# Second edge pass of a graph network on one core: channels by part, the dot part formed from input times harmonics on GpSimd

## The chip, the cores and the metric

The kernel runs on one core of a Trainium2 chip, in one launch. The metric is the device time of the launch in microseconds, as the median of several runs. 392 tiles of 128 rows (50000 nodes and edges, padded to 50176) pass through every stage.

## The reference, cut to what matters

Four graph layers follow each other, each with a residual and a layer norm. The change is in the third one (`_L2_gnn_ref`), in its messages:

```python
s = node_feats[:, :MUL]                       # MUL = 32
v = node_feats[:, MUL:].reshape(-1, MUL, 3)   # channel-major: 3 components of one channel side by side
xs = s @ W_up0 / f32(MUL) ** 0.5
xv = jnp.einsum('nmc,mk->nkc', v, W_up1) / f32(MUL) ** 0.5
ss, vv = xs[senders], xv[senders]
m0 = w[:, 0] * ss
m1 = w[:, 1][:, :, None] * ss[:, :, None] * Y1[:, None, :]
m2 = w[:, 2][:, :, None] * vv
m3 = w[:, 3] * (jnp.einsum('emc,ec->em', vv, Y1) / SQ3)
```

The messages are summed by receiver and mixed by `W_out0` and `W_out1`. `m3`, the dot of the gathered vector part with the direction `Y1` of the edge, is the dot part. It is linear in v, so mixing over channels and multiplying by `Y1` can change places.

## The kernel before

The stages follow one after the other, each a block of its own in which every engine has its own program and they meet through semaphores. The second edge pass (L1614 to L1786) works in 98 chunks of 512 edges; a tile is 128 channels by 512 edges, in float32. Edges are sorted by receiver, so the sum by receiver is a scan along the free axis with a mask. Its programs, for chunk k:

- GpSimd (L1624): four indirect DMAs gather the sender rows into `gat`, a ring of four chunks (helper `pool_gather`, recorded at L354). It waits only for `pe_t`: the chunk that used the slot has been transposed.
- SyncE: loads `h2s` (hidden layer of the radial network, L1636), `brd` (harmonics, one row of four broadcast to 32 partitions each, L1639) and the residual rows (L1647). `load` waits for `x_c` (L1758 of two chunks back) and `pe_s`.
- TensorE: `early` transposes the gathered rows into `ps[0]` (L1663) one chunk ahead; `late` multiplies by `w_vv` into `vv[slot]` (L1685), by the last radial weights (L1692, two halves), by `w_ss` (L1697), and then adds the dot part into `vv[slot]` with `w_dot` (L1701), for which it waits for `x_b`; last the 16 output matmuls of the chunk before (L1673, L1675).
- ScalarE: copies the transposed rows to `xin[slot]` (L1716), adds the biases of the radial weights (`wA` L1730, `wB` L1735), and issues the store (L1722).
- VectorE, per chunk: residual add of two chunks back (L1783), `vy = vv * brd` (L1749, signals `x_b`), `ss * wA` (L1755), times `brd` (L1758), scan A (L1764), `vv * wB` (L1770), scan B (L1773).

`slot` is the chunk's parity. The order on each engine is that in which its program is written; `hold` is a semaphore increment in front of an instruction. Before the change `vy` is formed from `vv`, the product of L1685, which lies in PSUM; the channels of a node lie as in the reference (three components of a channel side by side), and `w_vv` and `w_outA`/`w_outB` turn this into 32 scalar channels and three blocks of 32, one per component, and back.

Of the kernel before, what the change touches and what calls it, by code (L numbers as in the profile page):

```python
# [14 lines left out]
D = 128  # L15
N = 50000
TILES = 392
NP = TILES * P
# [32 lines left out]
RING = 4  # L51
# [36 lines left out]
def written_out(step):  # L88

    for k in range(C):  # L90
        step(Chunk(k // RING, k % RING))
# [69 lines left out]
def build(nc, a, out):  # L161
    with ExitStack() as ctx:
# [170 lines left out]
        def link(eng, sig, ins):  # L333

            ins.then_inc(sig.sem, 1)
            sig.base += 1
            eng.wait_ge(sig.sem, sig.base)


        def hold(eng, name):  # L340

            eng.sem_inc(turn[name], 1)  # L342
# [15 lines left out]
        def pool_gather(pool, c, table, index, width, freed, per=1, whole=False):  # L358

            pool_ready(pool, c, freed, per)  # L360
            for t in range(TPC):
                gather_tile(pool, c, t, table if whole else table[0:NP + (index is src_i), :], index, width)
# [240 lines left out]
        with nc.Block() as block:  # L603
# [26 lines left out]
            @block.vector  # L630
            def _(dve):
                dve.wait_ge(loaded.sem, l_base + 64)
                link(dve, dve_link, dve.tensor_tensor(m_f, cur, prv, ALU.is_equal))
                link(dve, x_a, dve.tensor_copy(m_u, m_f))
                link(dve, dve_link, dve.memset(o_f, 1.0))
                link(dve, dve_link, dve.memset(z_f, 0.0))

                link(dve, dve_link, dve.tensor_tensor_scan(c_f, m_f, o_f, 0.0, ALU.mult, ALU.add))
                link(dve, dve_link, dve.tensor_tensor_scan(q_f, m_f, z_f, 1.0, ALU.mult, ALU.add))
                link(dve, dve_link, dve.tensor_copy(sml[:, 0, 0:1], c_f[:, TILES - 1:TILES]))  # L640
                link(dve, x_b, dve.tensor_copy(sml[:, 0, 1:2], q_f[:, TILES - 1:TILES]))
                dve.wait_ge(pe_t.sem, 1)
                link(dve, dve_link, dve.tensor_copy(crow[:, 0:256], ps[0][0:1, 0:256]))
                link(dve, dve_link, dve.memset(crow[:, 256:257], 0.0))
                link(dve, x_b, dve.tensor_tensor_scan(crow[:, 257:385], crow[:, 128:256], crow[:, 0:128], 0.0,
                                                      ALU.mult, ALU.add))
                dve.wait_ge(pe_t.sem, 2)
                link(dve, dve_link, dve.tensor_copy(sml[:, 0, 2:3], ps[1][:, 0:1]))
                link(dve, x_b, dve.scalar_tensor_tensor(out=c_f, in0=q_f, scalar=sml[:, 0, 2:3], in1=c_f,
                                                        op0=ALU.mult, op1=ALU.add))  # L650

                link(dve, dve_link, dve.tensor_tensor(e_f, cur, nxt, ALU.not_equal))
                link(dve, dve_link, dve.tensor_scalar(z_f, cur, float(N), None, ALU.is_lt))
                link(dve, x_a, dve.tensor_tensor(e_f, e_f, z_f, ALU.mult))
                dve.wait_ge(act_link.sem, 1)
                link(dve, x_a, dve.reciprocal(s_f, c_f))

                link(dve, dve_link, dve.tensor_copy(part[0], c_f))
                link(dve, dve_link, dve.tensor_tensor(c_f, c_f, part[0], ALU.subtract))
                link(dve, dve_link, dve.tensor_copy(part[1], c_f))  # L660
                link(dve, dve_link, dve.tensor_tensor(c_f, c_f, part[1], ALU.subtract))
                link(dve, x_a, dve.tensor_copy(part[2], c_f))

                link(dve, dve_link, dve.tensor_tensor(b9[:, 6 * D:7 * D], b9[:, 6 * D:7 * D], bcast[0:9, 1, :], ALU.add))
                for j in range(3):
                    link(dve, dve_link, dve.tensor_copy(b9p, b9))
                    link(dve, dve_link, dve.tensor_tensor(b9, b9, b9p, ALU.subtract))
                    sel = w["third"][:, j:j + 1]
                    if j == 0:
                        link(dve, dve_link, dve.tensor_scalar(b9r, b9p, sel, None, ALU.mult))  # L670
                    else:
                        link(dve, dve_link, dve.scalar_tensor_tensor(out=b9r, in0=b9p, scalar=sel, in1=b9r,
                                                                     op0=ALU.mult, op1=ALU.add))
                link(dve, dve_link, dve.tensor_copy(bias9[:], b9r.rearrange("p (r d) -> p r d", d=D)))
                link(dve, dve_link, dve.tensor_copy(ones9[:], w["leads"][:]))
                link(dve, dve_link, dve.tensor_scalar(czero[:], bcast[:, 2:2 + L1, :], 0.0, None, ALU.max))

                dve.wait_ge(loaded.sem, l_base + 16 * 11)
                link(dve, dve_link, dve.tensor_copy(blocks[:, 2, 0:3, :], blocks[:, 2, 0:3, :].bitcast(I32)))
                link(dve, x_b, dve.tensor_copy(blocks[0:8, 2, 3, :], blocks[0:8, 2, 3, :].bitcast(I32)))  # L680
                dve.wait_ge(pe_t.sem, 3)
                for q, t in enumerate((ndst, ends, src_i)):
                    link(dve, dve_link, dve.tensor_copy(t[:], ps[2 + q][:, 0:TILES]))
# [929 lines left out]

        def big(i):  # L1614
            return lrg[:, i * CW:(i + 1) * CW]
        wA, wB, vy = (big(i) for i in range(3))
        vv = [ps[7], ps[1]]
        x2r = [big(9 + i) for i in range(RING)]
        sA = [big(5), big(6)]
# [1 line left out]
        with nc.Block() as block:  # L1621
            @block.gpsimd
            def _(pool):
                written_out(lambda c: pool_gather(pool, c, t_res[0:2 * NP, :], pos2_i, D, pe_t, whole=True))  # L1624

            @block.sync
            def _(sp):
                def load(c):
                    k, slot, n = c.k, c.slot, c.round
                    if not early_chunk(k):  # L1630
                        sp.wait_ge(x_c.sem, x_c.at(k - 1))
                        hold(sp, "sp")
                        sp.wait_ge(pe_s.sem, pe_s.at(2 * (k - 1)))
                        hold(sp, "sp")
                    for h in range(2):
                        sp.dma_start(h2s[64 * h:64 * h + 64, slot, :], r_h2[:, bass.ds(k * CW, CW)])\  # L1636
                          .then_inc(ld[slot].sem, 16)
                    for c in range(4):
                        sp.dma_start(brd[32 * c:32 * c + 32, slot, :],  # L1639
                                     r_y[c, bass.ds(k * CW, CW)].partition_broadcast(32)).then_inc(ld[slot].sem, 16)  # L1640

                def load_rows(c):
                    k = c.k
                    if not early_chunk(k, RING):
                        sp.wait_ge(added.sem, added.at(k - RING + 1))
                        hold(sp, "sp")
                    sp.dma_start(tiles(x2r[c.lap]), rows_of(t_x2e, k)).then_inc(rows_in[c.lap].sem, 16)  # L1647

                def load_both(c):
                    load_rows(c)  # L1650
                    load(c)
                paced(sp, load_both)

            @block.tensor
            def _(pe):
# [23 lines left out]
                def late(c):  # L1679
                    k, slot, n = c.k, c.slot, c.round  # L1680
                    pe.wait_ge(act_x.sem, act_x.at(k + 1))
                    if not early_chunk(k):
                        pe.wait_ge(x_d.sem, x_d.at(k - 1))
                    hold(pe, "pe")
                    pe.matmul(vv[slot][:], w["w_vv"][:], xin[:, slot, :], start=True, stop=True,  # L1685
                              skip_group_check=True).then_inc(x_a.sem, 1)
                    wait_loads(pe, slot, n, 6)
                    if not first(k):
# [5 lines left out]
                    if not first(k):  # L1694
# [3 lines left out]

                    pe.wait_ge(x_b.sem, x_b.at(k + 1))
                    hold(pe, "pe")  # L1700
                    pe.matmul(vv[slot][:], w["w_dot"][:], vy, start=False, stop=True,  # L1701
                              skip_group_check=True).then_inc(zeroed.sem, 1)
                    if not first(k):
                        out_rows(c.before)
# [4 lines left out]
            def _(act):  # L1709
                def early(c):  # L1710
                    k, slot, n = c.k, c.slot, c.round
                    act.wait_ge(pe_t.sem, pe_t.at(k + 1))
                    if not early_chunk(k):
                        act.wait_ge(x_a.sem, x_a.at(2 * (k - 1)))
                    hold(act, "act")
                    act.activation(xin[:, slot, :], ps[0][:], ACT.Copy).then_inc(act_x.sem, 1)  # L1716

# [23 lines left out]
            def _(dve):  # L1741
                def step(c):
                    k, slot, n = c.k, c.slot, c.round
                    wait_loads(dve, slot, n, 6)
                    dve.wait_ge(x_a.sem, x_a.at(2 * k + 1))
                    if not first(k):
                        dve.wait_ge(zeroed.sem, zeroed.at(k))
                    hold(dve, "dve")
                    dve.tensor_tensor(vy, vv[slot][:], brd[:, slot, :], ALU.mult).then_inc(x_b.sem, 1)  # L1749
                    dve.wait_ge(x_a.sem, x_a.at(2 * k + 2))  # L1750
                    dve.wait_ge(dve_d.sem, dve_d.at(2 * k + 1))
                    if not first(k):
# [486 lines left out]
```

## Time and profile before

| | us |
|---|---|
| median of 3 runs | 6478.27 |
| lowest, highest | 6473.31, 6479.79 |
| the profiled execution | 6480.68 |
| its span | 6479.1 |

The rows are from one profiled execution; all their times are counted from the start of its span. PE is TensorE, PEld its weight loads, DVE VectorE, ACT ScalarE, POOL GpSimd, SP SyncE; SPq is the queue of SyncE. A share of the whole span mixes stages with different limits, so a change in one stage is read from that stage's own stretch. "Idle before, releaser" is the time for which an engine stood still in front of a group, and what ended it.

### The profile page before, as it was taken

What the parts mean: (1) busy time and instruction counts of PE and PEld (TensorE: products, weight loads), DVE (VectorE), ACT (ScalarE), POOL (GpSimd) and SP (SyncE); (2) the same over time, 40 slices, a digit from 0 to 9 for tenths busy, and PEclk for the clock granted to TensorE, in tenths of its full rate; (3) what the DMA queues carried; (4) which work ended last, traced back from release to release, by engine and by line L of the source; (5) the groups of instructions that cost most, each with busy time, mean ns of one, the idle gap of its engine ahead of it and who ended that gap; (6) DMA issues with size and microseconds to landing.
All of it is one profiled execution on the core that took longest, in us unless ns stands there. A gap on an engine that the chain in (4) does not pass through costs nothing. (4 is left out here: it accounts for less than half of the span.)

```text
span 6479.1 us, 116332 instructions
## 1 busy us (share of the span) xinstructions
PE 4299.1 (66%) x18623; PEld 2880.1 (44%) x18623; DVE 4866.7 (75%) x13184; ACT 3131.8 (48%) x7268; POOL 4019.9 (62%) x3943
## 2 busy tenths in 40 slices
PE   1999100099989997887888788879998677710000
PEld 0777000056656665555555566645554455510000
DVE  3999655488867776887888888878887766647777
ACT  0444333333345554443444677742224888834444
POOL 1776666477766655775765555555553888875554
PEclk9999555555555555555555777789998978755555
DMA  4666799944457876776777889866665666656665
GB/s 128 176 176 173 197 223 203 189 99 102 102 149 195 196 195 165 197 198 162 198 195 185 278 303 303 304 200 197 196 196 139 125 119 120 119 117 180 182 181 160
DMA packets 1122431, 1169.20 MB, mean 180 GB/s; under 512 B 149233, under 2 KB 826965, under 8 KB 1121886
## 3 DMA queue, kind: packets, MB, share of 16 engines
q1 hardware_dynamic: 490756, 613.96, 31.9%
q0 software_dynamic: 169344, 257.55, 22.0%
q10 hardware_dynamic: 462208, 296.52, 14.8%
q14 instruction: 104, 0.85, 0.0%
q8 instruction: 19, 0.31, 0.0%
HBM read 764.54 MB, written 417.01 MB: 182 GB/s over the span
## 5 line engine op out<-in xcount | busy, mean ns | idle before, releaser
L354 POOL DMA_INDIRECT gat<-t_h,pos_i x1176 | 1129.3, 960 | 601.2 <-issue 305.7
L1201 PE MATMUL ps<-gcn_w,scn 128*128 128x128 f32 x3136 | 1186.6, 481 | 116.4 <-DVE scn L1331 106.3
L1201 PEld LDWEIGHTS ps<-gcn_w,scn 128*128 128x128 f32 x3136 | 786.5, 307 | 342.0 <-issue 190.3
L1825 POOL DMA_INDIRECT t_acc<-dev,sidx x392 | 616.4, 1572 | 223.0 <-issue 95.9
L1269 ACT ACTIVATE res<-ps,ndst 128x128 f32<-128x128 f32 x1568 | 448.6, 370 | 510.6 <-PE ps L1203 510.4
L354 POOL DMA_INDIRECT gat<-t_x,dpt_i x392 | 370.1, 944 | 333.2 <-DVE lrg L1565 201.9
L354 POOL DMA_INDIRECT gat<-t_res,endp_i x392 | 369.8, 943 | 327.0 <-ACT ps L2135 227.3
L354 POOL DMA_INDIRECT gat<-t_res,pos_i x392 | 369.8, 943 | 295.1 <-PE ps L1663 168.9
L1331 DVE TENSOR_TENSOR_SCAN scn<-mask,scn,ps 128x512 f32<-128x512 f32 (+1 forms) x388 | 495.5, 1277 | 72.6 <-DVE ps L1327 69.9
L354 POOL DMA_INDIRECT gat<-t_agg,endp_i x392 | 379.8, 969 | 240.1 <-issue 109.4
L354 POOL DMA_INDIRECT gat<-t_x1e,src_i x392 | 401.1, 1023 | 150.6 <-issue 119.2
L1179 PE MATMUL ps<-ident,sml 128*4 128x128 f32 x196 | 57.5, 396 | 648.6 <-DVE pos_i L1309 648.3
L354 POOL DMA_INDIRECT gat<-in_x,src_i x392 | 378.7, 966 | 124.7 <-issue 109.5
L1203 PE MATMUL ps<-bias,sq 9*128 9x128 bf16 x1568 | 437.8, 279 | 0.0
L1342 DVE TENSOR_TENSOR dev<-res,czero 128x512 f32<-128x512 f32 x392 | 269.4, 687 | 187.5 <-ACT res L1269 186.5
L1467 PE MATMUL ps<-ident,lrg 128*128 128x128 f32 x1568 | 311.5, 364 | 114.1 <-DVE tmp L1542 95.9
L1183 PE MATMUL ps<-ident,gat 128*128 128x128 f32 x1176 | 321.3, 427 | 45.8 <-DMA gat<-t_h,pos_i 45.8
L1347 DVE TENSOR_TENSOR dev<-dev,ends 128x512 f32<-128x512 f32 x392 | 273.8, 699 | 92.2 <-DVE dev L1342 88.5
L1250 ACT ACTIVATE dev<-dev 128x512 f32<-128x512 f32 x392 | 247.2, 631 | 171.3 <-DVE dev L1347 170.0
L1241 ACT ACTIVATE ps<-ps,aff 128x512 f32<-128x512 f32 x294 | 220.2, 749 | 208.9 <-ACT res L1269 116.9
L933 DVE TENSOR_SCALAR lrg<-lrg 128x256 bf16<-128x256 bf16 x1568 | 319.5, 295 | 0.0
L1467 PEld LDWEIGHTS ps<-ident,lrg 128*128 128x128 f32 x1568 | 250.0, 189 | 149.4 <-issue 141.7
(283 smaller groups left out, 10836.3 us busy)
## 6 DMA issues: line engine op xcount, KB each, us to landing
t_h<-res ACTq DMA_DIRECT2D x392, 256.0 KB
lrg<-t_h SPq DMA_DIRECT2D x392, 256.0 KB
t_acc<-zer SPq DMA_DIRECT2D x294, 256.0 KB
brd<-r_ns SPq DMA_DIRECT2D x294, 256.0 KB
lrg<-t_acc SPq DMA_DIRECT2D x294, 256.0 KB
lrg<-e_src SPq DMA_DIRECT2D x196, 256.0 KB
t_res<-dev ACTq DMA_DIRECT2D x196, 256.0 KB
lrg<-t_res SPq DMA_DIRECT2D x196, 256.0 KB
```

What stands on the lines that cost most here:

```text
L354: pool.indirect_dma_start(gat[:, c.lap, t, 0:width], None, table, bass.IndirectOffsetOnAxis(ap=index[:, at:at + 1], axis=0))\
L933: dve.tensor_scalar(hot[:, slot, t, q, :], iota_b, key_f[:, q, bass.ds(k * TPC + t, 1)], None, ALU.is_equal).then_inc(x_i.sem, 1)
L1183: mm = pe.transpose(ps[slot][:, t * P:(t + 1) * P], rows_in, ident[:])
L1201: pe.matmul(ps[4 + slot][:, t * P:(t + 1) * P], scn[:, slot, t * P:(t + 1) * P], gcn_w[:, l, :], start=True, stop=False)
L1203: mm = pe.matmul(ps[4 + slot][:, t * P:(t + 1) * P], sq9[:, slot, t * P:(t + 1) * P], bias9[:, l, :], start=False, stop=True)
L1250: act.activation(dev[:, slot, 1, :], dev[:, slot, 0, :], ACT.Square).then_inc(act_q.sem, 1)
L1269: op = act.activation(res[:, slot, t, 0:D], ps[4 + slot][:, t * P:(t + 1) * P], ACT.Relu, scale=ndst[:, bass.ds(k * TPC + t, 1)])
L1331: dve.tensor_tensor_scan(scn[:, slot, :], mask[:, bass.ds(k * CW, CW)], ps[slot][:], 0.0 if first(k) else scn[:, 1 - slot, CW - 1:CW], ALU ...
L1342: dve.tensor_tensor(tiles(dev[:, slot, 0, :]), res[:, slot, :, 0:D], czero[:, l:l + 1, :].to_broadcast([P, TPC, D]), ALU.subtract)\
L1347: dve.tensor_tensor(tiles(dev[:, slot, 0, :]), tiles(dev[:, slot, 0, :]), ends[:, bass.ds(k * TPC, TPC)].unsqueeze(2).to_broadcast([P, TPC ...
L1467: mm = pe.transpose(ps[l][:, t * P:(t + 1) * P], hin[:, slot, l, t, :], ident[:])
L1825: pool.indirect_dma_start(t_acc[lane], bass.IndirectOffsetOnAxis(ap=sidx[:, at:at + 1], axis=0), summed_rows[:, k % RING, t, :], None, com ...
```

## The change

The host permutes the 128 channels of the node features (`by_part`): first the 32 scalar channels, then three blocks of 32, one per component. Every weight and bias that touches these channels is permuted with them, and the output is permuted back on the host. `w_vv`, `w_outA` and `w_outB` so become block diagonal. The product with the harmonics is now taken of the input, `vy = xin * brd`, both in SBUF, and `w_dot` holds `up1` in each of three blocks, so that one matmul mixes the channels and sums the components. `w_dot` is scaled by 3^-0.5 once, by one new VectorE instruction in the setup. The product moves from VectorE to GpSimd, where it stands behind the gathers of two chunks later; `vy` gets two buffers. ScalarE's copy into `xin` and SyncE's load of `brd` wait for `x_b` too, since GpSimd now reads both. On VectorE L1749 and its waits go.

```diff
@@ setup, VectorE @@
                 link(dve, dve_link, dve.tensor_copy(ones9[:], w["leads"][:]))
+                link(dve, dve_link, dve.tensor_scalar(w["w_dot"][:], w["w_dot"][:], 3.0 ** -0.5, None, ALU.mult))
                 link(dve, dve_link, dve.tensor_scalar(czero[:], bcast[:, 2:2 + L1, :], 0.0, None, ALU.max))
@@ second edge pass @@
-        wA, wB, vy = (big(i) for i in range(3))
+        wA, wB = big(0), big(1)
+        vy = [big(2), big(3)]
...
-                written_out(lambda c: pool_gather(pool, c, t_res[0:2 * NP, :], pos2_i, D, pe_t, whole=True))
+                def along(c):
+                    k, slot, n = c.k, c.slot, c.round
+                    wait_loads(pool, slot, n, 6)
+                    pool.wait_ge(act_x.sem, act_x.at(k + 1))
+                    if not early_chunk(k):
+                        pool.wait_ge(zeroed.sem, zeroed.at(k - 1))
+                    hold(pool, "pool")
+                    pool.tensor_tensor(vy[slot], xin[:, slot, :], brd[:, slot, :], ALU.mult).then_inc(x_b.sem, 1)
+
+                for k in range(C + 2):
+                    if k < C:
+                        pool_gather(pool, Chunk(k // RING, k % RING), t_res[0:2 * NP, :], pos2_i, D, pe_t, whole=True)
+                    if k >= 2:
+                        along(Chunk((k - 2) // RING, (k - 2) % RING))
...
                         sp.wait_ge(x_c.sem, x_c.at(k - 1))
+                        hold(sp, "sp")
+                        sp.wait_ge(x_b.sem, x_b.at(k - 1))
                         hold(sp, "sp")
...
-                    pe.matmul(vv[slot][:], w["w_vv"][:], xin[:, slot, :], start=True, stop=True,
+                    pe.matmul(vv[slot][:], w["w_vv"][:], xin[:, slot, :], start=True, stop=False,
                               skip_group_check=True).then_inc(x_a.sem, 1)
...
                     pe.wait_ge(x_b.sem, x_b.at(k + 1))
                     hold(pe, "pe")
-                    pe.matmul(vv[slot][:], w["w_dot"][:], vy, start=False, stop=True,
+                    pe.matmul(vv[slot][:], w["w_dot"][:], vy[slot], start=False, stop=True,
                               skip_group_check=True).then_inc(zeroed.sem, 1)
...
                     if not early_chunk(k):
                         act.wait_ge(x_a.sem, x_a.at(2 * (k - 1)))
+                        act.wait_ge(x_b.sem, x_b.at(k - 1))
...
-                    dve.wait_ge(x_a.sem, x_a.at(2 * k + 1))
-                    if not first(k):
-                        dve.wait_ge(zeroed.sem, zeroed.at(k))
-                    hold(dve, "dve")
-                    dve.tensor_tensor(vy, vv[slot][:], brd[:, slot, :], ALU.mult).then_inc(x_b.sem, 1)
@@ host @@
+    by_part = np.concatenate([np.arange(32)] + [np.arange(32 + c, D, 3) for c in range(3)])
...
-        w_vv[32 + c:D:3, b:b + 32] = up1
-        w_outA[b:b + 32, 32 + c:D:3] = o1[0:32]
-        w_outB[b:b + 32, 32 + c:D:3] = o1[32:64]
-        w_dot[np.arange(b, b + 32), np.arange(32)] = 3.0 ** -0.5
+        w_vv[b:b + 32, b:b + 32] = up1
+        w_outA[b:b + 32, b:b + 32] = o1[0:32]
+        w_outB[b:b + 32, b:b + 32] = o1[32:64]
+        w_dot[b:b + 32, 0:32] = up1
```

## Rows read from the trace of the kernel before

**Rows 1.** The page: busy time, share of the span and instructions of each engine.
```profile
PE 4299.1 (66%) x18623; PEld 2880.1 (44%) x18623; DVE 4866.7 (75%) x13184; ACT 3131.8 (48%) x7268; POOL 4019.9 (62%) x3943
```

**Rows 2.** Windows: stretch, busy time per engine, granted clock, DMA share, GB/s.
```profile
4600.00:4700.00 100.00, 94.23 (x451) 52.32 (x450) 86.35 (x106) 27.96 (x45) 56.10 (x61) 1.00 0.69 196
4800.00:4900.00 100.00, 94.32 (x452) 52.41 (x451) 86.54 (x105) 27.95 (x45) 56.34 (x60) 1.00 0.69 197
```

**Rows 3.** One line's instructions, L1755: duration ns min/median/max, first and last start.
```profile
L1755 DVE TENSOR_TENSOR ps<-ps,lrg x98: 686/696/700, 4291.8 to 4939.4; 128x512 f32<-128x512 f32 x98
```

**Rows 4.** Timeline of VectorE over one chunk: start, us, operation, idle before it.
```profile
4605.31 0.70 DVE L1755 TENSOR_TENSOR ps<-ps,lrg 128x512 f32<-128x512 f32 x1 [0.32 <-PE ps L1697]
4606.16 0.70 DVE L1758 TENSOR_TENSOR ps<-ps,brd 128x512 f32<-128x512 f32 x1
4607.12 1.28 DVE L1764 TENSOR_TENSOR_SCAN lrg<-mask,lrg,ps 128x512 f32<-128x512 f32 x1 [0.26 <-DVE ps L1758]
4608.64 0.70 DVE L1770 TENSOR_TENSOR ps<-ps,lrg 128x512 f32<-128x512 f32 x1 [0.24 <-DVE lrg L1764]
4609.49 1.28 DVE L1773 TENSOR_TENSOR_SCAN lrg<-mask,lrg,ps 128x512 f32<-128x512 f32 x1
4610.69 0.67 DVE L1783 SCALAR_TENSOR_TENSOR res<-ps,lrg 128x512 f32<-128x512 f32 x1
4611.27 0.68 DVE L1749 TENSOR_TENSOR lrg<-ps,brd 128x512 f32<-128x512 f32 x1
4611.86 0.69 DVE L1755 TENSOR_TENSOR ps<-ps,lrg 128x512 f32<-128x512 f32 x1
```

**Rows 5.** Timeline of the same chunk, other engines: loads, copy, two dot matmuls.
```profile
4601.65 2.06 SPq L1639 DMA_DIRECT2D brd<-r_y  x4
...
4602.23 0.60 ACT L1716 ACTIVATE xin<-ps 128x512 f32<-128x512 f32 x1 [3.70 <-PE ps L1663]
...
4605.14 1.10 PE L1701 MATMUL ps<-lrg,w_w_dot 128*128 128x512 f32 x2 [0.15 <-DVE lrg L1749]
...
4612.09 0.67 PE L1701 MATMUL ps<-lrg,w_w_dot 128*128 128x512 f32 x1 [0.66 <-DVE lrg L1749]
```

**Rows 6.** Waits from 4300 to 4930 us: us in total, times, longest.
```profile
POOL gat L354 <- PE ps L1663: 168.9, 85, 2.3
...
PE ps L1701 <- DVE lrg L1749: 36.6, 92, 0.8
...
DVE ps L1755 <- PE ps L1697: 12.9, 45, 0.3
```

**Rows 7.** Timeline of GpSimd, two unblocked gathers, each of one tile.
```profile
4337.51 0.94 POOL L354 DMA_INDIRECT gat<-t_res,pos_i  x1 [0.30 <-issue]
4338.75 0.94 POOL L354 DMA_INDIRECT gat<-t_res,pos_i  x1 [0.30 <-issue]
```

**Rows 8.** Timeline, start of the stage: first and thirteenth gather, first dot matmul.
```profile
4275.05 0.95 POOL L354 DMA_INDIRECT gat<-t_res,pos_i  x1 [32.23 <-POOLq L1422]
...
4290.04 0.95 POOL L354 DMA_INDIRECT gat<-t_res,pos_i  x1 [0.30 <-issue]
...
4291.44 1.02 PE L1701 MATMUL ps<-lrg,w_w_dot 128*128 128x512 f32 x2
```

**Rows 9.** Timeline of GpSimd at start-up: its plain operations, one behind the other.
```profile
1.13 0.20 POOL L386 MEMSET ident<- 128x128 f32 x1
1.27 0.20 POOL L386 MEMSET below<- 128x128 f32 x1
...
1.60 0.51 POOL L386 MEMSET zer<- 128x512 f32 x1
2.06 0.52 POOL L386 MEMSET one<- 1x512 f32 x1
...
3.02 0.29 POOL L391 TENSOR_SCALAR_AFFINE_SELECT ident<-ident 128x128 f32<-128x128 f32 x1 [0.16 <-POOL idx L387]
3.26 0.29 POOL L391 TENSOR_SCALAR_AFFINE_SELECT below<-below 128x128 f32<-128x128 f32 x1
```

**Rows 10.** One line's instructions, L676: the VectorE operation beside the new one.
```profile
L676 DVE TENSOR_SCALAR czero<-bcast x1: 426/426/426, 65.9 to 65.9; 128x512 f32<-128x512 f32 x1
```

More of the change, by code:

```diff
@@ L2185 @@
     dst = edges(g["dst"], NP - 1)
+    by_part = np.concatenate([np.arange(32)] + [np.arange(32 + c, D, 3) for c in range(3)])
     x = np.zeros((ROWS, D), f32)
-    x[:N] = g["x"]
+    x[:N] = g["x"][:, by_part]
     up0, up1 = g["L2_gnn_W_up0"], g["L2_gnn_W_up1"]
@@ L2212 @@
         "edge_rows": edges(g["edge_attr_64"], 0),
-        "pool_wT": np.ascontiguousarray(g["L0_gnn_pool_w"].T), "lin_wT": np.ascontiguousarray(g["L0_gnn_lin_w"].T),
-        "pool_b": g["L0_gnn_pool_b"][:, None], "lin1_w": g["L1_gnn_lin1_w"],
-        "bias_rows": np.concatenate([g["L0_gnn_lin_b"][None], g["L0_gnn_bias"][None], g["L1_gnn_bs"]]),
-        "rows": np.concatenate([g["L1_gnn_bs"], g["L1_gnn_lin1_b"][None], g["L3_gnn_b2"][None],
-                                g["L0_gnn_lin_b"][None]]),
+        "pool_wT": np.ascontiguousarray(g["L0_gnn_pool_w"].T[by_part]),
+        "lin_wT": np.ascontiguousarray(g["L0_gnn_lin_w"].T[:, by_part]),
+        "pool_b": g["L0_gnn_pool_b"][:, None], "lin1_w": g["L1_gnn_lin1_w"][:, by_part],
+        "bias_rows": np.concatenate([g["L0_gnn_lin_b"][None, by_part], g["L0_gnn_bias"][None, by_part], g["L1_gnn_bs"]]),
+        "rows": np.concatenate([g["L1_gnn_bs"], g["L1_gnn_lin1_b"][None, by_part], g["L3_gnn_b2"][None, by_part],
+                                g["L0_gnn_lin_b"][None, by_part]]),
         "third": np.tile(np.eye(3, dtype=f32), (3, 1)),
         "leads": np.repeat((np.arange(9) < 3).astype(f32)[:, None], P, axis=1),
-        "gcn_w": g["L1_gnn_Ws"], "bsT": np.ascontiguousarray(g["L1_gnn_bs"].T),
+        "gcn_w": np.concatenate([g["L1_gnn_Ws"][0:1, by_part], g["L1_gnn_Ws"][1:]]), "bsT": np.ascontiguousarray(g["L1_gnn_bs"].T),
         "gamT": np.ascontiguousarray(g["L1_gnn_gammas"].T), "betT": np.ascontiguousarray(g["L1_gnn_betas"].T),
@@ L2226 @@
         "mlp_b2A": b2[colA][:, None], "mlp_b2B": b2[colB][:, None],
-        "W1": np.concatenate([g["L3_gnn_W1"], g["L3_gnn_b1"][None]]), "W2": g["L3_gnn_W2"],
+        "W1": np.concatenate([g["L3_gnn_W1"], g["L3_gnn_b1"][None]]), "W2": g["L3_gnn_W2"][:, by_part],
         "centre": np.repeat(np.arange(8, dtype=f32) / f32(7), 16)[:, None],
@@ L2237 @@
     r = run_bass_kernel_spmd(nc, [feed], core_ids=[0])
-    return r.results[0]["out_x"][:N]
+    return r.results[0]["out_x"][:N][:, np.argsort(by_part)]
```

## The prediction

> **What bounds the kernel now.** I read the shares of the engines first: no engine is full over the whole span [rows 1], so the stage has to be found and read by itself. The busy time in stretches of 100 us shows the second edge pass from about 4275 to 4950 us, its stretches alike [rows 2]: TensorE busy 94.2%, VectorE 86.4%, GpSimd 56.1%, the granted clock 1.00, which is the 2.4 GHz level. The first and last start of one VectorE line give the pace: (4939.4 - 4291.8) / 97 = 6.676 us a chunk, 98 chunks [rows 3]. All that follows is about this number.
>
> The timeline of one chunk shows two loops. **VectorE** runs seven operations nearly back to back [rows 4]. Start to start they take 0.85 (L1755), 0.96 (L1758), 1.52 (L1764), 0.85 (L1770), 1.20 (L1773), 0.58 (L1783) and 0.59 us (L1749, the multiplication that goes): 6.55 in this chunk, 0.32 of it a wait in front of L1755. **TensorE** goes from one dot matmul (L1701) to the next in 12.09 - 5.14 = 6.95 us, of which 0.66 us is its wait for L1749 [rows 5]: its own work is 6.29. The table of waits says the same in the mean: in a window of 630 us, which is 94 chunks, L1701 waits 36.6 us for L1749, 0.389 us a chunk [rows 6], and 6.676 - 0.389 = 6.287. In the other direction L1755 waits for L1697 in 45 chunks, 12.9 us. So the two engines hold each other: TensorE waits for a product that VectorE forms at the end of its list, and VectorE then waits for the matmul that TensorE started late. GpSimd is behind neither: it waits 168.9 us for free gather slots [rows 6].
>
> **What is removed.** L1749 leaves VectorE, which saves 0.59 us start to start [rows 4]. Its loop becomes 6.55 - 0.32 - 0.59 = 5.64 and, if it still waits about 0.3 us in front of L1755, 5.96. That is under 6.287, so VectorE is out of the way. TensorE's wait for L1749 goes, and what remains of it is 6.287 us a chunk. The matmuls keep their shapes and count: w_dot is only filled differently, stop=False changes no work, and a permutation of channels on the host moves the same bytes. I cost these at nothing.
>
> **What is added on GpSimd.** A 128x512 multiplication of two SBUF inputs per chunk, after the four gathers of two chunks later. An unblocked gather takes 1.25 us start to start, 0.94 of it busy and 0.30 in front of it [rows 7]; from 4275.05 to 4290.04 there are twelve, so 1.249 each [rows 8], and four are 5.00 us. The multiplication has no row on this engine, so I bound it. Lower end: a memset 128x512, 0.46 us start to start, which reads nothing. Upper end of the operation itself: built from the rows of start-up [rows 9]. The memset goes from 0.14 us at 128 columns to 0.46 at 512, 0.83 ns a column and 0.03 fixed. The affine select, one read and one write, starts every 0.24 to 0.25 us at 128 columns, which is 1.64 ns a column: a read adds 0.81. A second read makes 2.45, and 512 x 2.45 ns + 0.03 = 1.29 us, an estimate from these rows. I take 1.29, as a second input has to be read.
>
> Second unknown: whether the multiplication has a gap of its own like the 0.30 us in front of each gather. The memsets and selects have none among themselves, and a satisfied wait at a chunk's edge adds nothing either (every fourth of the twelve gathers of [rows 8] has one). So 0 to 0.30, and I take 0.05, near the elementwise rows. GpSimd's loop is then 5.00 + 1.29 + 0.05 = **6.34 us**, with 5.46 (the memset) and 6.59 as ends. Anything under 6.287 is hidden by TensorE.
>
> A rule of the Trainium skill speaks against the move. GPSIMD Engine Reference, Elementwise side-by-side cycle accounting, puts a two-input operation at about 2.6 cycles of 1.2 GHz per element, about half VectorE's speed, and calls GpSimd the wrong choice for elementwise work. By that page 512 elements are at least 1.11 us (estimate), the loop would be about 6.11 and TensorE the bound. No row here shows the operation.
>
> **What is queued behind it.** GpSimd is in order, so the gathers of chunk k+3 stand behind the multiplication of chunk k, and this waits for xin of k (L1716), for brd (L1639), and for the dot matmul of k-2. The ring holds four chunks. In [rows 5] the L1716 at 4602.23 belongs to the chunk whose dot matmul comes at 4612.09, since TensorE transposes one chunk ahead. brd of that chunk is issued from 4601.65 to 4603.71. So the operands are there some 6 to 9 us before the product is due, and chunk k+3 is gathered some two periods before its transpose. Neither wait decides. ScalarE's new wait (xin free again) and SP's (brd free again) ask for a product two chunks back. On SP six loads of a later chunk stand behind it, on ScalarE two bias activations and a store. All are past by then in either case: nothing.
>
> **Sum.** At the start the twelve gathers end by 4290.04 and the product of chunk 0 by 4291.4, and L1701 of chunk 0 began at 4291.44 anyway [rows 8]: no start cost, but no lead for GpSimd either. The last two products have no gathers in front, and run at TensorE's pace. L1701 of the last chunk comes 0.2 us behind its L1755 of 4939.4, at 4939.6. After: 4291.4 + 95 x 6.34 + 2 x 6.287 = 4906.3, that is 33.3 us earlier. The extra scaling of w_dot in the setup is one 128x128 VectorE operation with a link; a 128x512 one took 0.43 us there [rows 10], so at most 0.5, and I take 0.3. Against the profiled execution: 6480.7 - 33.3 + 0.3 = 6447.7. It lay 2.4 us above the median of 6478.3, so the forecast is **6445 us**.
>
> **Rivals.** (1) TensorE is the bound, GpSimd hidden: 97 x (6.676 - 6.287) = 37.7 saved, 6441. It is my forecast's neighbour and belongs to the same case: loops from 6.287 to 6.40 give 6441 to 6451. Chance 0.50. For it: the small memset rows. (2) GpSimd becomes the bound, with a gap of its own: at 6.59, 4291.4 + 95 x 6.59 + 12.6 = 4930.0, 9.6 us saved, 6469. Chance 0.25 for 6451 to 6472. For it: every gather shows the 0.30. (3) Slower: GpSimd's multiplication and VectorE's operations hold each other up at SBUF. VectorE is busy 86% of the time, in pieces of 0.67 to 1.28 us [rows 4]. If the product has to wait for the one in progress, about half a piece to a whole one, 0.5 to 1.28 us, the loop is 6.84 to 7.62. Half way at 7.2 the last dot comes at 4291.4 + 95 x 7.2 + 12.6 = 4988, which is 48 us later, 6527. It decides from a slot of the multiplication of 6.69 - 5.00 = 1.69 us. Against it: the gathers kept 0.94 us next to every VectorE operation, but they read no tile. Chance 0.14. (4) The change does not bring it, as another wait takes the place of the one removed: TensorE's mlp matmul waits for ScalarE's bias steps, and L1673 for VectorE's scan. In [rows 5] and [rows 6] neither waits now, and VectorE gets 0.6 us earlier. 6472 to 6482, chance 0.11.
>
> The Trainium skill's SBUF page, SBUF: two separate sides, says that a VectorE operation with two SBUF inputs and a GpSimd operation that reads SBUF lock each other out for a whole instruction. All VectorE operations in [rows 4] have one tensor input in PSUM, so by that rule there is no contention and (3) would not happen. The scans' start value in SBUF is the doubt.
>
> **How the numbers follow.** What a measurement of this kernel can tell from no change is about 0.2%, 13 us, so faster means below 6465. Case 1 lies below it, and of case 2 about 0.21: faster 0.71. The rest of case 2 and nearly all of case 4: same 0.14. Case 3 and a bit of case 4: slower 0.15. The range goes from 6437 (TensorE's loop 0.04 us shorter) to 6480, which takes in cases 1 and 2 and most of 4, some 0.85, and leaves out case 3.
>
> **What would show it.** In the profile after, VectorE has six operations a chunk; the pace (first to last start of the L1755 line over 97) is 6.29 to 6.40; GpSimd shows the multiplication at 1.1 to 1.3 us, and gathers back to back with it, with hardly a wait for transposes. L1701 waits for GpSimd under 0.1 us on average. If GpSimd's loop is over 6.69 or the multiplication lasts over 1.6 us, case 3 holds. If the pace is over 6.4 and GpSimd still idles, case 4 does, and its wait stands in the table of waits. Wrong would also be a granted clock under 1.00 in this stage, which TensorE, never idle for longer than now, gives no reason to expect.

## The result, and the profile after

| | before | after |
|---|---|---|
| median | 6479.03 us (4 runs) | 6436.37 us (4 runs, 6428.37 to 6442.37) |
| ratio | | 0.9931, 95% interval 0.991 to 0.9951 |
| span of the profiled execution | 6479.1 us | 6426.8 us |
| pace of the second edge pass | 6.676 us a chunk | 6.178 us a chunk |

Forecast were 6445 us and 6437 to 6480: the time lies 0.6 us under the range, 42.7 us below the kernel before where 33 were expected. By the total alone this is a narrow miss, as the four runs spread over 14 us. The pace shows it clearly: 6.29 to 6.40 us a chunk were forecast. The pace is again first to last start of the `ss * wA` line, now L1768, over 97: (4887.0 - 4287.7) / 97. In [rows 3] it was 6.676. That is 97 x 0.498 = 48.3 us from this stage. The rest of the difference between the two spans lies ahead of the stage, whose first L1755 or L1768 came anywhere between 4261.6 and 4294.8 us in the executions below (4287.7 and 4261.6 for the same changed kernel). What comes behind the last one took 1539.7 us before and 1539.8 after. So the change is read from the pace, and the totals are its check.

One line's instructions in the changed kernel (duration min/median/max, first and last start), for L1768 and for the new multiplication on GpSimd:

```profile
L1768 DVE TENSOR_TENSOR ps<-ps,lrg x98: 687/700/700, 4287.7 to 4887.0; 128x512 f32<-128x512 f32 x98
...
L1633 POOL TENSOR_TENSOR lrg<-xin,brd x98: 1268/1277/1289, 4285.3 to 4881.7; 128x512 f32<-128x512 f32 x98
```

The same stretch as in [rows 2], busy time per engine, granted clock, DMA share and GB/s:

```profile
4600.00:4700.00 100.00, 100.00 (x485) 56.29 (x484) 84.69 (x98) 30.21 (x49) 82.47 (x81) 1.00 0.76 213
```

TensorE has gone from 94.2 to 100 us of 100, VectorE from 86.4 to 84.7, GpSimd from 56 to 82, the clock stayed at 1.00. By this view TensorE is the bound, with nothing left to gain. The timeline of one chunk (start, duration, operation, idle before it and its releaser) tells something else:

```profile
4600.03 0.94 POOL L354 DMA_INDIRECT gat<-t_res,pos_i  x1 [0.30 <-issue]
...
4600.73 1.28 DVE L1786 TENSOR_TENSOR_SCAN lrg<-mask,lrg,ps 128x512 f32<-128x512 f32 x1
4600.99 1.29 POOL L1633 TENSOR_TENSOR lrg<-xin,brd 128x512 f32<-128x512 f32 x1
...
4601.39 1.12 PE L1714 MATMUL ps<-xin,w_w_ss 128*128 128x512 f32 x2
...
4602.42 1.10 PE L1718 MATMUL ps<-lrg,w_w_dot 128*128 128x512 f32 x2
4602.43 0.96 POOL L354 DMA_INDIRECT gat<-t_res,pos_i  x1 [0.16 <-issue]
...
4603.35 0.38 PE L1690 MATMUL ps<-w_w_outA,lrg 128*128 128x128 f32 x2
...
4603.70 0.96 POOL L354 DMA_INDIRECT gat<-t_res,pos_i  x1 [0.30 <-PE ps L1718]
...
4604.96 0.95 POOL L354 DMA_INDIRECT gat<-t_res,pos_i  x1 [0.31 <-issue]
...
4606.22 0.94 POOL L354 DMA_INDIRECT gat<-t_res,pos_i  x1 [0.30 <-issue]
...
4607.17 1.29 POOL L1633 TENSOR_TENSOR lrg<-xin,brd 128x512 f32<-128x512 f32 x1
...
4608.61 1.10 PE L1718 MATMUL ps<-lrg,w_w_dot 128*128 128x512 f32 x2
```

GpSimd goes round in 4607.17 - 4600.99 = 6.18 us without a stop: multiplication, 0.16, gather, then three gathers with 0.30 in front, and the next multiplication at once. Both dot matmuls (L1718) begin 0.14 to 0.15 us behind the end of a product (4602.28, 4608.46), and no idle time is shown in front of either. The waits from 4300 to 4880 us (us in total, times, longest) have no line of TensorE waiting for GpSimd at all. VectorE still stands idle ahead of `ss * wA` (L1768), in 94 chunks and for 20.3 us in total. Only 3.2 of them are put down to the ss matmul, and 17.1 to nothing that the profile shows ("issue"):

```profile
POOL gat L354 <- issue: 99.1, 369, 0.3
...
DVE ps L1768 <- issue: 17.1, 81, 0.4
DVE ps L1768 <- PE ps L1714: 3.2, 13, 0.3
```

So two readings are open. **T**: TensorE's own loop is 6.18 and GpSimd just fits beside it. **G**: GpSimd paces at 6.18 and TensorE's loop is shorter. And a third question: was it the wait for L1749, or VectorE's 0.59 us for it, that held the kernel before?

### The profile page after: what moved, and what is told of

It reads as the page before. It is cut to its first block and busy times, and to the rows that moved or that the text cites. A ratio compares the mean times of both kernels' runs of the same rounds, so it can differ in the third digit from the quotient of the medians.

```text
span 6426.8 us, 116595 instructions
## 1 busy us (share of the span) xinstructions
PE 4278.3 (67%) x18623; PEld 2872.6 (45%) x18623; DVE 4817.4 (75%) x13087; ACT 3126.8 (49%) x7268; POOL 4147.9 (65%) x4041
## 5 line engine op out<-in xcount | busy, mean ns | idle before, releaser
L1184 PE MATMUL ps<-ident,gat 128*128 128x128 f32 x1176 | 321.1, 427 | 50.8 <-DMA gat<-t_h,pos_i 49.0
```

What stands on the lines that cost most here:

```text
L1184: mm = pe.transpose(ps[slot][:, t * P:(t + 1) * P], rows_in, ident[:])
```

## Experiments: who paces at 6.18

**The changed kernel again**, beside the next three.

> The changed kernel unchanged, beside the others. Pace of the second edge pass in its first profile: 6.18 us a chunk (start to start of the ss*wA line). Both theories: the same pace, 6425 to 6443 us.

Measured: 6412.07 us against 6455.81 before, ratio 0.9931 (0.9914 to 0.9947), pace (4874.5 - 4275.6) / 97 = 6.174. A third time, further below, the ratio was 0.9915 (0.9901 to 0.9928) and the pace 6.174. The absolute times differ from those of the first pair; the pace does not. The expected 6425 to 6443 us was missed for that reason.

**No product at all.**

```diff
-                def along(c):
...
+                written_out(lambda c: pool_gather(pool, c, t_res[0:2 * NP, :], pos2_i, D, pe_t, whole=True))
...
-                    pe.wait_ge(x_b.sem, x_b.at(k + 1))
-                    hold(pe, "pe")
-                    pe.matmul(vv[slot][:], w["w_dot"][:], vy[slot], start=False, stop=True,
+                    pe.matmul(vv[slot][:], w["w_dot"][:], xin[:, slot, :], start=False, stop=True,
...
-                        act.wait_ge(x_a.sem, x_a.at(2 * (k - 1)))
-                        act.wait_ge(x_b.sem, x_b.at(k - 1))
+                        act.wait_ge(zeroed.sem, zeroed.at(k - 1))
```

SyncE's wait for `x_b` goes too.

> The product with the harmonics is left out altogether: no engine forms it, and the dot matmul multiplies xin instead, waiting for nothing. Everything else is as in the changed kernel. Theory T (TensorE is the bound at 6.18 and GpSimd just fits): pace 6.17 to 6.19, the time of the changed kernel within 5 us. Theory G (GpSimd paces, since each dot matmul starts 0.15 us behind the end of the product, which the profile hides in modelled matmul ends): pace clearly under, 5.9 to 6.1, 10 to 25 us less than the changed kernel.

Measured: 6393.03 us, ratio 0.99 (0.9883 to 0.9916). Its L1750 (`ss * wA`) and its window:

```profile
L1750 DVE TENSOR_TENSOR ps<-ps,lrg x98: 686/700/700, 4266.9 to 4853.1; 128x512 f32<-128x512 f32 x98
```

```profile
4600.00:4700.00 100.00, 100.00 (x501) 59.43 (x502) 86.51 (x99) 30.43 (x49) 62.14 (x66) 1.00 0.80 217
```

Its TensorE from the ss matmul to the first output matmul, to be laid beside L1714, L1718 and L1690 above:

```profile
4603.72 1.13 PE L1699 MATMUL ps<-xin,w_w_ss 128*128 128x512 f32 x2
4604.68 1.02 PE L1701 MATMUL ps<-xin,w_w_dot 128*128 128x512 f32 x2
...
4605.54 0.38 PE L1675 MATMUL ps<-w_w_outA,lrg 128*128 128x128 f32 x2
```

Pace 586.2 / 97 = 6.043, 19 us less than the changed kernel: T falls. TensorE is shown 100% busy here at 6.04 as it was at 6.18. What differs is the busy time of its weight loads (PEld), 59.43 us against 56.29, and the count of matmuls in the window, 501 against 485. The count is rough, though: a kernel further below with a pace of 6.205 has 488 in the same window.

Is 6.04 TensorE's floor, or that of VectorE, which has six operations a chunk here as in the changed kernel? VectorE has slack: from its residual add (L1778) to `ss * wA` (L1750) it takes 0.71 and 0.78 us in two chunks of this trace, where 0.58 us is enough [rows 4, L1783].

**Half the product on GpSimd.**

```diff
-                    pool.tensor_tensor(vy[slot], xin[:, slot, :], brd[:, slot, :], ALU.mult).then_inc(x_b.sem, 1)
+                    pool.tensor_tensor(vy[slot][:, 0:HW], xin[:, slot, 0:HW], brd[:, slot, 0:HW], ALU.mult).then_inc(x_b.sem, 1)
```

The other half of both `vy` buffers is set to zero once, ahead of the loop.

> GpSimd multiplies the first 256 of the 512 columns only (the other half of the product is left out, zero). Its operation should take 0.66 us in place of 1.28 and its loop 5.55 in place of 6.18. Theory T: pace 6.18, same time as the changed kernel. Theory G: the pace falls to TensorE's floor, that of the kernel without the product.

```profile
L1772 DVE TENSOR_TENSOR ps<-ps,lrg x98: 686/700/700, 4263.5 to 4849.6; 128x512 f32<-128x512 f32 x98
...
L1637 POOL TENSOR_TENSOR lrg<-xin,brd x98: 722/727/748, 4260.8 to 4844.5; 128x256 f32<-128x256 f32 x98
```

6389.54 us, pace 6.042, the same as without any product. The operation takes 0.73 us, not 0.66. G holds: with the dependency and all semaphores in place, only GpSimd's loop made shorter, the pace falls to TensorE's floor.

**More work on GpSimd.**

```diff
+                    if k:
+                        pool.wait_ge(pool_link.sem, pool_link.at(k))
+                    pool.tensor_tensor(big(4)[:, 0:HW], xin[:, slot, 0:HW], brd[:, slot, 0:HW], ALU.mult).then_inc(pool_link.sem, 1)
```

> GpSimd forms in addition a product of 256 columns into a scratch tile in each chunk, about 0.65 us more. Both theories: GpSimd's loop is 6.8 and the pace with it, 60 us more than the changed kernel, 6495 to 6505, that is, slower than the kernel before. A theory by which GpSimd has slack of some 0.1 to 0.4 us would give 6455 to 6490.

Here TensorE's wait for GpSimd is seen at last, in front of the dot matmul, us and times:

```profile
L1771 DVE TENSOR_TENSOR ps<-ps,lrg x98: 686/700/700, 4273.2 to 4936.7; 128x512 f32<-128x512 f32 x98
```

```profile
  POOL lrg L1636: 55.5, 95
```

6475.68 us, 63.6 above the changed kernel on the same chip (60 expected; the absolute 6495 to 6505 was missed, as all times of this set lie lower), ratio to before 1.0027 (1.0017 to 1.0037). Pace 6.840, so 0.666 for an operation shown as 0.74: GpSimd had no slack, and a loop of this length on GpSimd would have made the change a loss. The table of waits gives 55.5 / 95 = 0.58 us a chunk, while TensorE's round was 6.84 - 6.04 = 0.80 longer than its own loop. The difference, 0.22 us a chunk, is not shown as idle.

Start times tell where it lies. From 4400 to 4800 us, the means over the 54 to 62 chunks in which all three matmuls are recorded, in us:

| | pace | ss matmul to dot matmul | of it shown as idle | dot matmul to the first output matmul | rest of the round |
|---|---|---|---|---|---|
| before | 6.676 | 1.52 | 0.38 | 0.93 | 4.23 |
| changed | 6.178 | 1.02 | 0.00 | 0.93 | 4.22 |
| no product | 6.043 | 0.96 | 0.00 | 0.86 | 4.22 |
| more work on GpSimd | 6.840 | 1.70 | 0.57 | 0.93 | 4.21 |

The rest of TensorE's round is the same at all four paces, so everything that it stands still lies on the two sides of the dot matmul. Over the kernel without the product this is 0.63 us a chunk before the change, of which 0.38 were shown as idle; 0.13 in the changed kernel, of which nothing was shown; and 0.81 here, of which 0.57 were shown.

## Experiments: what held the kernel before

**The work without the wait**, from the kernel before:

```diff
-                    dve.wait_ge(x_a.sem, x_a.at(2 * k + 1))
                     if not first(k):
-                        dve.wait_ge(zeroed.sem, zeroed.at(k))
-                    hold(dve, "dve")
-                    dve.tensor_tensor(vy, vv[slot][:], brd[:, slot, :], ALU.mult).then_inc(x_b.sem, 1)
+                        dve.wait_ge(x_b.sem, x_b.at(k))
+                    hold(dve, "dve")
+                    dve.tensor_tensor(vy, brd[:, slot, :], brd[:, slot, :], ALU.mult).then_inc(x_b.sem, 1)
...
-                    pe.wait_ge(x_b.sem, x_b.at(k + 1))
-                    hold(pe, "pe")
-                    pe.matmul(vv[slot][:], w["w_dot"][:], vy, start=False, stop=True,
+                    pe.matmul(vv[slot][:], w["w_dot"][:], xin[:, slot, :], start=False, stop=True,
```

> From the kernel before. VectorE keeps an operation of the same size in the place of L1749 (brd times brd, its result is used by nobody), and the dot matmul multiplies xin and waits for nothing. So the product is left out, but VectorE's work is not. Tells the wait from the work. If the wait was what held the pace: VectorE alone then runs at 6.55 - 0.32 = 6.23, and the pace falls from 6.68 to 6.23 to 6.30, 36 to 43 us less than the kernel before. If VectorE's work was what held it: 6.6 to 6.7, within 10 us of the kernel before.

**The new algebra with VectorE in its old place** (from the changed kernel, GpSimd only gathers):

```diff
+                    dve.wait_ge(act_x.sem, act_x.at(k + 1))
+                    if not early_chunk(k):
+                        dve.wait_ge(zeroed.sem, zeroed.at(k - 1))
+                    hold(dve, "dve")
+                    dve.tensor_tensor(vy[slot], xin[:, slot, :], brd[:, slot, :], ALU.mult).then_inc(x_b.sem, 1)
```

> The changed kernel's layout and weights, product of xin and brd, two buffers, but formed by VectorE where L1749 stood; GpSimd only gathers. Tells the algebra (input times harmonics) from the engine. Theory: the operation stands behind the same work of VectorE, so TensorE waits for it as before: pace 6.6 to 6.7, the kernel before within 10 us. Rival (freeing it from the L1685 matmul was worth something): 6.3 to 6.5, 17 to 36 us less.

**The same, ahead of the residual add:**

```diff
-                piped(dve, (add_rows, 2), (step, 0))
+                piped(dve, (add_rows, 3), (step, 1), (along, 0))
```

> As the last, but VectorE forms the product one chunk ahead of the rest of its work, behind scan B, so that nobody waits for it. VectorE's work is that of the kernel before, GpSimd only gathers. Theory: VectorE's own loop of 6.23 is the bound: pace 6.23 to 6.3, 36 to 43 us less than before, that is, nearly all that the move to GpSimd brings (6.18). Rival (only taking the work off VectorE brings time): 6.6 to 6.7.

One line each, the `ss * wA` of the three kernels in this order:

```profile
L1752 DVE TENSOR_TENSOR ps<-ps,lrg x98: 689/692/700, 4294.8 to 4922.4; 128x512 f32<-128x512 f32 x98
```

```profile
L1760 DVE TENSOR_TENSOR ps<-ps,lrg x98: 690/699/700, 4287.3 to 4932.9; 128x512 f32<-128x512 f32 x98
```

```profile
L1755 DVE TENSOR_TENSOR ps<-ps,lrg x98: 685/690/700, 4278.9 to 4907.0; 128x512 f32<-128x512 f32 x98
```

| | pace | ratio to before | 95% interval |
|---|---|---|---|
| work kept, no wait | 6.470 | 0.9972 | 0.996 to 0.9983 |
| new algebra, old place | 6.656 | 1.0001 | 0.999 to 1.0011 |
| ahead of the residual add | 6.475 | 0.9977 | 0.9964 to 0.9989 |

Permuting the channels and multiplying the input changes nothing by itself: the time is that of the kernel before. Taking the wait out brings 0.20 us a chunk, 20 us in all, and not the 36 to 43 that were expected. The last kernel shows why; VectorE from one L1755 to the next:

```profile
4602.26 0.69 DVE L1755 TENSOR_TENSOR ps<-ps,lrg 128x512 f32<-128x512 f32 x1
...
4603.09 0.70 DVE L1758 TENSOR_TENSOR ps<-ps,brd 128x512 f32<-128x512 f32 x1
...
4604.05 1.28 DVE L1764 TENSOR_TENSOR_SCAN lrg<-mask,lrg,ps 128x512 f32<-128x512 f32 x1 [0.26 <-DVE ps L1758]
...
4605.47 0.70 DVE L1770 TENSOR_TENSOR ps<-ps,lrg 128x512 f32<-128x512 f32 x1
...
4606.32 1.28 DVE L1773 TENSOR_TENSOR_SCAN lrg<-mask,lrg,ps 128x512 f32<-128x512 f32 x1
...
4607.51 0.67 DVE L1783 TENSOR_TENSOR lrg<-xin,brd 128x512 f32<-128x512 f32 x1
...
4608.10 0.68 DVE L1792 SCALAR_TENSOR_TENSOR res<-ps,lrg 128x512 f32<-128x512 f32 x1
...
4608.70 0.69 DVE L1755 TENSOR_TENSOR ps<-ps,lrg 128x512 f32<-128x512 f32 x1
```

There is no wait for another engine in it, and it takes 6.44 us. That, and not 6.23, is VectorE's loop with the product in it. "One chunk ahead" was also too much said in the expectation: in this order the product comes one operation earlier, and the dot matmul still waits for it, 19.2 us in 90 chunks. It did not matter, as VectorE was the bound.

So the 0.50 us a chunk of the change are 0.20 of mutual waiting, gone once the product no longer comes last on a busy engine, and 0.30 from VectorE's 6.47 down to GpSimd's 6.18. Another 0.13 down to TensorE's 6.04 is left lying, because the product went to an engine that then has 6.18 us of work.

## Experiments: splitting the product, and the shared SBUF port

**Split, VectorE's part ahead of L1768** (here L1775):

```diff
-                    pool.tensor_tensor(vy[slot], xin[:, slot, :], brd[:, slot, :], ALU.mult).then_inc(x_b.sem, 1)
+                    pool.tensor_tensor(vy[slot][:, 0:CW - P], xin[:, slot, 0:CW - P], brd[:, slot, 0:CW - P], ALU.mult).then_inc(x_b.sem, 1)
...
+                    dve.tensor_tensor(vy[slot][:, CW - P:CW], xin[:, slot, CW - P:CW], brd[:, slot, CW - P:CW], ALU.mult).then_inc(x_j.sem, 1)
```

The dot matmul and ScalarE's copy into `xin` wait for this piece too, through `x_j`; so it is in the two splits that follow.

> From the changed kernel: GpSimd multiplies 384 of the 512 columns, VectorE the last 128 ahead of L1768. GpSimd's loop: its operation goes from 1.28 to about 1.0 us, loop 5.90; VectorE's 5.64 + 0.2 = 5.84 and its wait for the ss matmul; TensorE's floor 6.04 (kernel without the product). Theory G: pace 6.04 to 6.10, 8 to 13 us less than the changed kernel. Rival (VectorE's added piece brings its wait for TensorE back): 6.15 to 6.3.

Measured: pace (4908.9 - 4282.9) / 97 = 6.454, ratio 0.9978 (0.9964 to 0.9992): slower than the changed kernel. The rival's mechanism holds, and its price was too low. The idle time ahead of the dot matmul and ahead of `ss * wA`:

```profile
  DVE lrg L1769: 16.6, 30
```

```profile
  PE ps L1714: 35.8, 47
```

The piece takes only 0.28 us, but it stands where L1749 stood, and with it TensorE and VectorE wait for each other again. It lasted 0.27 to 0.34 us in all 98 chunks and never ran beside GpSimd's multiplication, so the two did not hold each other up here. GpSimd had slack: it stood idle for 50.8 us in 68 chunks until brd had landed.

**Split, VectorE's part for the next chunk between L1771 and L1777** (here L1784 and L1790), and the changed kernel beside it:

```diff
+                    if not (isinstance(k, int) and k == C - 1):
+                        piece(c.after)
                     dve.wait_ge(x_c.sem, x_c.at(k + 1))
```

> The changed kernel unchanged, as the measure for the next one on the same chip: pace 6.18, ratio to the kernel before 0.991 to 0.995.

> From the changed kernel: GpSimd multiplies 384 columns, and VectorE multiplies the last 128 of the next chunk between L1771 and L1777, where it otherwise stands still for 0.26 us for its own result. So the piece is formed a whole chunk ahead, unlike in the split before, where the dot matmul waited for it. Theory G: GpSimd's loop 5.9, VectorE's 5.85 to 5.95, TensorE's floor 6.04: pace 6.04 to 6.10, 8 to 13 us less than the changed kernel. Rival: the piece asks for brd of the next chunk, which is issued only just before, so VectorE waits for the load in the middle of its list: 6.2 to 6.5, no gain or slower than the changed kernel.

Measured for the changed kernel: ratio 0.9915, pace 6.174, as expected. For the split: ratio 0.996 (0.9946 to 0.9974), pace 6.470. The rival holds: VectorE stands 19.8 us in 42 chunks until brd has landed. But there is something else in its timeline:

```profile
4605.13 1.76 DVE L1769 TENSOR_TENSOR lrg<-xin,brd 128x128 f32<-128x128 f32 x1
4605.72 1.01 POOL L1633 TENSOR_TENSOR lrg<-xin,brd 128x384 f32<-128x384 f32 x1
...
4611.65 1.00 POOL L1633 TENSOR_TENSOR lrg<-xin,brd 128x384 f32<-128x384 f32 x1
...
4612.30 0.51 DVE L1769 TENSOR_TENSOR lrg<-xin,brd 128x128 f32<-128x128 f32 x1
```

A piece that takes 0.28 us alone takes 0.51 or 1.76, and ends 0.16 us behind the end of GpSimd's multiplication both times (4606.89 against 4606.73, 4612.81 against 4612.65). Of the 98 pieces of the stage, 90 end 0.14 to 0.17 us behind it, whether they last 0.30 or 1.76 us, and the multiplication keeps its 1.0 us. Seven did not run beside it, and one had begun 0.16 us ahead and took 0.29. So an operation of VectorE with two SBUF inputs was held up until GpSimd's multiplication was over. The Trainium skill (SBUF — State Buffer, SBUF: two separate sides) says that of a VectorE operation with two SBUF inputs and a GpSimd operation that reads SBUF the one that starts first has the shared ports for its whole instruction, and the other is blocked. 85 of the 90 agree, as they began behind the multiplication. The other five are recorded as begun 0.13 to 0.59 us ahead of it, the first case shown among them, and still ended behind it; starts on GpSimd are rough in a profile, and why that happened stays open. How much of the lost time is the wait for brd and how much the longer piece, this run does not separate.

In the changed kernel VectorE's operations each have a tensor input in PSUM, and nothing is held up: the scan L1786 and L1633 run over each other for about a microsecond in every chunk (the timeline above), and the scans stay at 1279 to 1282 ns.

**A two-input operation on VectorE**, an attempt to see this by itself:

```diff
+                    dve.tensor_tensor(big(4)[:, 0:HW], brd[:, slot, 0:HW], brd[:, slot, HW:CW], ALU.mult).then_inc(dve_link.sem, 1)
```

> From the changed kernel: VectorE has one operation more per chunk, 256 columns of brd times brd into a scratch tile, ahead of L1768: the only one of its operations with two tensor inputs in SBUF. Its loop goes from 5.85 to about 6.2. By the rule of shared ports (the third rival of the prediction) GpSimd's multiplication would sometimes wait for it: its durations spread upward from 1.28 us by up to 0.4, or VectorE's operation spreads upward from 0.4 by up to 1.3. If there is no contention, both keep one duration within 0.03 us.

```profile
L1766 DVE TENSOR_TENSOR lrg<-brd x98: 400/415/424, 4252.0 to 4866.4; 128x256 f32<-128x256 f32 x98
```

One duration, but it says nothing of the port: in none of the 98 chunks did the operation run beside GpSimd's, so they never met. This is a single run. Its pace was 6.205, and its VectorE never waited for another engine from 4300 to 4850 us: 0.35 us start to start for the added operation and 5.85 for the other six.

**Split, VectorE's part behind scan A:** the `piece(c.after)` call moved two operations down, ahead of the waits of L1783.

> As the split in the gap, but the piece of 128 columns stands behind scan A (L1777) and ahead of L1783, where brd of the next chunk has landed by the last trace, and where GpSimd's multiplication should be over. Theory: in the split before, two things cost the gain, the wait for brd and the stop of VectorE's two-input piece until the end of GpSimd's multiplication (0.15 us behind it each time). With both out of the way: the piece lasts 0.28 us, pace 6.05 to 6.12, that is 0.06 to 0.13 less than the changed kernel's 6.18, and a ratio to the kernel before of 0.989 to 0.992. Rival (the piece and GpSimd's multiplication still meet, now that GpSimd is free to start it whenever its operands come): durations of the piece up to 1.3 us, pace 6.2 to 6.45.

```profile
L1769 DVE TENSOR_TENSOR lrg<-xin,brd x98: 265/267/993, 4267.5 to 4859.3; 128x128 f32<-128x128 f32 x98
...
L1781 DVE TENSOR_TENSOR ps<-ps,lrg x98: 686/700/700, 4274.8 to 4862.3; 128x512 f32<-128x512 f32 x98
```

Measured: 6398.04 us, ratio 0.9908 (0.9893 to 0.9923), pace 587.5 / 97 = 6.057. The theory held. The piece lasts 0.27 us in most chunks. In 21 it ran beside the multiplication; 14 of these lasted 0.33 to 0.99 us, and all 14 ended 0.15 to 0.17 us behind it. This is 0.12 us a chunk, 11.6 us, better than the changed kernel by the pace, and 0.014 above TensorE's floor. The ratios alone (0.9908 against 0.9931 and 0.9915) cannot tell the two apart.

## Why the prediction was wrong, step by step

- **The bound before**: right in kind. The kernel with the work and without the wait ran 0.20 us a chunk faster. TensorE's wait is not gone but has shrunk, from 0.63 to 0.13 us a chunk, all of it unshown. VectorE's has not shrunk (20.3 us, where [rows 6] has 12.9), but VectorE is no longer in the loop that sets the pace, so it costs nothing.
- **VectorE's loop** 5.64 after the change, 6.23 with the product: wrong. I took the 0.32 us wait of the first row of [rows 4] from an interval that begins behind it. Without that slip 6.55 less 0.1 of a wait inside is 6.45, and the runs give 6.44 to 6.47; without the product, 0.59 less, it is 5.85. The sum did not hang on it, since both are under 6.18, but the expectations of two runs did.
- **TensorE's own loop** 6.287: wrong, it is 6.043. I subtracted the idle time shown in front of L1701 (0.389) from the pace and took the rest as work. About 0.24 us of standing still were not shown as idle; they lie between the ss and the dot matmul and behind the dot matmul, by the table of start times above. The floor of the forecast, rival 1 at 6441 us and the low end of the range rested on this number; TensorE at 6.043 would have been 61 us less, 6478.3 - 61 = 6417.
- **GpSimd's loop** 6.34: right in kind, it is the bound, but mis-sized; it measures 6.18. The multiplication itself was priced at 1.29 us and takes 1.28, in part by luck: 2.45 ns a column and 0.03 us fixed were taken, and the runs with 256 and 512 columns give 2.15 ns and 0.18 us. It starts 0.02 us behind a gather, not 0.05. What was missed is the gather behind it, which has 0.16 us in front of it, and not the 0.30 of a gather behind a gather. So the slot of the multiplication is 6.18 - 5.00 = 1.18 us, where I had 1.34: 95 x 0.16 = 15 us. With 6.18 my sum gives 4291.4 + 95 x 6.18 + 2 x 6.04 = 4890.6, 49 us less; the stage measured 48. The Trainium skill (GPSIMD Engine Reference, Elementwise side-by-side cycle accounting) has 2.6 cycles of 1.2 GHz per element for such an operation, which is 2.17 ns (estimate). The runs agree with about 2.15 ns a column.
- **Both terms were needed for the miss.** With GpSimd's loop right and TensorE's still at 6.287, the forecast would have been rival 1, TensorE as the bound at 6441 us, inside the range and with the wrong engine. That no time under 6437 seemed possible came from the 6.287, and that the time did not fall to 6417 came from GpSimd.
- **Start, loads, queues, setup**: nothing visible. The first dot matmul came 16.8 us behind the first gather, before 16.4. ScalarE's and SyncE's new waits do not show. The clock stayed at 1.00, as said.
- **What would show it**: L1718 should wait for GpSimd under 0.1 us on average. The table of waits shows nothing, and start times show 0.13.
- **Rival 3** (contention): did not happen; the mechanism exists but needs two SBUF inputs on VectorE, as the last runs show. **Rival 2** (GpSimd the bound) happened at a lower price. **Rival 4** did not.

## What to carry to other kernels

When TensorE waits for another engine, subtracting the idle time shown in front of the waiting matmul does not give its own loop; a kernel in which nothing has to be waited for does, and so do the start times of the matmuls on either side of the waiting one. Work moved to an idle engine is only free if that engine's whole loop, with the gaps around each kind of instruction, stays under that floor: here it did not by 0.14 us, and giving back a quarter of the columns recovered 0.12 of it. Where a piece stands in the order of a busy engine matters more than how long it is: the same 128 columns on VectorE made the pace 0.28 us longer than the changed kernel's in one place, and 0.12 shorter in another.

## What the runs showed of the hardware

- TensorE was shown busy for 100 us of 100 at a pace of 6.04 and at one of 6.18, with its weight loads busy for 59.4 and 56.3 us. The busy share of TensorE did not tell that it stood still for 0.13 us a chunk; start times and the weight loads did.
- In front of a matmul that waited for another engine, the profile showed 0.38 us idle of 0.63 that were lost, 0.57 of 0.81, and 0 of 0.13.
- GpSimd's multiplication of two float32 inputs in SBUF took 0.73, 1.00 and 1.28 us for 256, 384 and 512 columns. From 256 to 512 that is 0.55 us, or 2.15 ns a column, which leaves 0.18 us fixed.
- A 128-column multiplication of two SBUF inputs on VectorE took 0.27 us alone. Where it ran beside GpSimd's multiplication of two SBUF inputs, it ended 0.14 to 0.17 us behind that one in 90 of 91 chunks of one run, up to 1.76 us long.
